# The place of ScalarE's bias copies between the exponentials of a three-bank attention loop

## The chip, the cores and the metric

One Trainium2 chip, all 8 cores, one program on each, with no exchange between the cores. The time is the device time of the slowest core in microseconds (us). TensorE multiplies matrices into PSUM, VectorE and ScalarE work on tiles, GpSimd (POOL) does small elementwise work here, SyncE (SP) issues nearly all transfers.

## What is computed

Two graph layers over 3327 nodes with 128 features. Layer 0 is a normalized graph convolution. Layer 1 is an attention with 128 channels as heads ("d") of 8 numbers each ("h"), with the adjacency matrix added twice as a bias to every head's scores:

```python
h = relu(layernorm(x));  x = x + relu((D^-1/2 (adj + I) D^-1/2 h) @ weight)
h = relu(layernorm(x))
q, k, v = (h @ W.T).reshape(128, 3327, 8)
a = einsum('dnh,dmh->dnm', q, k) * scale + adj + adj
out = einsum('dnm,dmh->dnh', softmax(a, axis=2), v)
x = x + out.reshape(n, 1024) @ Wo.T
```

Each core does 16 of the 128 heads for all nodes.

## The kernel before, in words

After layer 0 and the projections (some 230 us), the attention runs in two interleaved strands. The first finds row maxima: units of TensorE matmuls into the two X tiles, which VectorE sweeps with the adjacency rows added (`sweep`, line 610, with line 607 and a chain on POOL for the last 256 columns). There are 2 groups of 8 heads x 13 x 52 = 1352 units, and they run 76 units (`LEAD`) ahead of the second strand. After each 52 units VectorE reduces (line 584) and transposes (line 590) what was found.

The second strand makes the output. Work is cut into 364 jobs: 14 blocks of query columns (256 wide in the first and the last, 512 in the other 12) by 26 tiles of 128 keys. A job has one PSUM bank out of three (S, bank = job mod 3) and goes through 8 heads. First the adjacency tile `adj_key` is copied into the bank as the bias (line 1066 on ScalarE; line 1097 on VectorE for the last 39 jobs, from `BIAS_MOVES` = 325 on). Then for each head a matmul adds the scores into the bank (`scores`, line 1128, with `start=False`), and ScalarE takes the exponential of the bank into `prob` (`exponential`, line 1047). Nothing clears the bank between heads: queries and keys of the next head come with the negated ones of the head before, so that each matmul turns one head's scores into the next one's. Each bank's chain is serial: the matmul of head d waits for the exponential of head d-1, the bias of the next job for the eighth exponential, and the first matmul of the next job for that bias. Three banks in turn hide this.

The order is written out by hand. A "fill" f is one score matmul and its exponential; fill f belongs to bank f mod 3. The banks start 3 and 6 rounds apart (`OFF`), so that their jobs end at different fills. TensorE's program repeats one step, `ORDER` = "bx0y1": b is a group of eight O matmuls (line 1148, prob times values of fills 28 earlier, two of a job's eight quarters), x and y are the two halves of one maxima unit (line 646, or 644 for the last columns), 0 and 1 are two fills. A step thus has two fills and one unit; score matmuls and X matmuls use different rows of the array. There are 1456 steps.

ScalarE's program is the fills in order: for each f `exponential(f)`, then `turn(f)`, which issues the bias of job j+3 when job j's eighth exponential was `LATER[bank]` fills ago. Once per block it first copies O out to `o_sb` (line 1075). A bias waits (`bias_ready`) for its bank's eighth exponential and for its `adj_key` transfer, which SyncE issues four jobs ahead, after the bias five jobs back has ended.

```python
    LATER = (1, 0, 1)
                        def turn(f):
                            for late in range(2):
                                j, d = job_of(f - late)
                                if d == GH - 1 and LATER[j % 3] == late and j + 3 < BIAS_MOVES:
                                    nc.scalar.activation(*bias_ready(act, j + 3), ACT.Copy).then_inc(s_b[j % 3], 1)
...
                            exponential(f)
                            turn(f)
```

Of the kernel before, what the change touches and what calls it, by code (L numbers as in the profile page):

```python
# [10 lines left out]
def graph_layers_kernel(nc, n_nodes, n_heads_all, x_own, adj_own, adj, adj_keys, w0, wqkv, wo, ahead_behind, own_next, out):  # L11
# [44 lines left out]
    TURNED = 5  # L56
    FIRST = 28
    DEFER = 2
    LATER = (1, 0, 1)

    WARM_UP, WARM_FROM, WARM_TO = -12, 14, 110
    WARM_AT, BURST = (26, 640), 12
# [52 lines left out]
    with ExitStack():  # L115
# [288 lines left out]
        with ExitStack() as shared:  # L404
# [245 lines left out]
            with ExitStack() as c4:  # L650
# [52 lines left out]
                def job_of(f):  # L703
                    i = f // 3 - OFF[f % 3]
                    return (3 * (i // 8) + f % 3, i % 8) if i >= 0 else (-1, 0)
# [81 lines left out]
                def bias_ready(eng, j):  # L787

                    if j >= 3:
                        eng.wait_ge(s_e[j % 3], 8 * (j // 3))  # L790
                    eng.wait_ge(s_ak[j % AK], 16 * (j // AK + 1))
                    return S[j % 3][:, 0:width(j // NT)], adj_key[j % AK][:, 0:width(j // NT)]
# [67 lines left out]
                with nc.Block() as block:  # L860
# [179 lines left out]
                    def _(act):  # L1040
# [21 lines left out]
# [5 lines that stand above are left out]
# [207 lines left out]
def build_program(nc, n, f, heads, h):  # L1274
    tokens = -(-n // CORES)
    n_pad = -(-n // P) * P
    fp32 = mybir.dt.float32
    shapes = {"x_own": (n_pad, f), "adj_own": (n_pad, n_pad), "adj": (n_pad, n_pad), "adj_keys": (n_pad, n_pad), "w0": (f, f),
              "wqkv": (f, 3, CORES, heads * h // CORES), "wo": (heads, h, f), "ahead_behind": (P, 2, CORES), "own_next": (heads, 2)}
    args = [nc.dram_tensor(f"in_{k}", s, fp32, kind="ExternalInput").ap() for k, s in shapes.items()]  # L1280
    out = nc.dram_tensor("out_0", (tokens, f), fp32, kind="ExternalOutput").ap()
    graph_layers_kernel(nc, n, heads, *args, out)
# [40 lines left out]
```

## Time and profile before

| | before |
|---|---|
| median of 3 runs | 2116.63 us (2116.33 to 2117.18) |
| the profiled execution | 2114.04 us |
| its span on the slowest core (core 1) | 2112.3 us |
| spans of the eight cores | 2102.9 to 2112.3 us |

The span is the time from the first to the last instruction on a core; the profiled execution's own time is that of the whole program on the slowest core, 1.7 us more. The busy share of an engine counts time in which at least one of its instructions runs. A timeline row gives the start in us from the span's start and how long the row took; instructions of one line that follow each other are merged, with their count behind x. A group in brackets at the end of a row tells how long the engine had been idle and what released it.

### The profile page before, as it was taken

The numbers are of one execution on the slowest core, as the hardware profiler recorded it, in microseconds if no ns is written. First come the engines' busy times: TensorE is split into PE (matmuls) and PEld (weight loads), VectorE is DVE, ScalarE is ACT, GpSimd is POOL, SyncE is SP. The second block draws the span as 40 slices with busy tenths as digits, with TensorE's granted clock in tenths as the row PEclk, the third lists the DMA queues.
The fourth block names the chain that finished last, engine by engine and source line by source line (L and its number), as shares of the span: only waits on it lengthen the run. The fifth ranks groups of instructions, "written<-read, shape, count | busy, mean of one in ns | idle before, by whom it ended". The sixth has DMA issues, their size and how long they took to land. (4 is left out here: it accounts for less than half of the span.)

```text
span 2112.3 us, 46918 instructions; the slowest of 8 cores (2102.9 to 2112.3 us)
## 1 busy us (share of the span) xinstructions
PE 1881.2 (89%) x18171; PEld 547.3 (26%) x18171; DVE 1762.9 (83%) x2914; ACT 1691.5 (80%) x3366; POOL 1218.7 (58%) x1889
## 2 busy tenths in 40 slices
PE   3445238999999999999999999999999999999998
PEld 3113002332222222222222222222222222222345
DVE  5775569999999999999999999999999999991112
ACT  3103002669999999999999999999999999999874
POOL 2220635776758667676766758667676766753000
PEclk9557558999999999999999999999999999999999
DMA  9974843634344443434454675443434444332211
GB/s 295 338 271 102 132 94 79 123 106 123 106 123 115 116 122 111 125 108 123 124 132 120 141 141 137 112 125 115 117 113 119 121 113 115 112 93 56 73 44 30
DMA packets 201879, 262.16 MB, mean 124 GB/s; under 512 B 95076, under 2 KB 133405, under 8 KB 198071
## 3 DMA queue, kind: packets, MB, share of 16 engines
q1 hardware_dynamic: 200669, 256.53, 45.2%
q10 hardware_dynamic: 986, 2.63, 0.7%
q8 instruction: 142, 2.33, 0.5%
q14 instruction: 82, 0.67, 0.1%
HBM read 250.83 MB, written 8.25 MB: 123 GB/s over the span
## 5 line engine op out<-in xcount | busy, mean ns | idle before, releaser
L1047 ACT ACTIVATE prob<-S 128x512 f32<-128x512 f32 (+1 forms) x2912 | 1480.4, 564 | 102.1 <-PE S L1128 81.7
L610 DVE CUSTOM_DVE_ANT_0 swept<-X,adj_row 128x1024 f16<-128x1024 f32 x1248 | 1458.0, 1220 | 75.7 <-PE X L646 53.9
L1148 PE MATMUL O<-prob,v_pad 128*32 128x256 f32 (+1 forms) x11648 | 885.4, 376 | 5.0 <-ACT o_sb L1075 4.9
L646 PE MATMUL X<-mk,mq 40*128 40x512 f16 x2496 | 772.3, 392 | 74.7 <-DVE m_part L610 40.2
L1128 PE MATMUL S<-q_blk,k_res 60*128 60x512 f16 (+1 forms) x2912 | 804.0, 368 | 19.0 <-ACT S L1066 4.0
L569 POOL TENSOR_TENSOR sums<-sums 128x512 f32<-128x512 f32 (+4 forms) x520 | 315.6, 607 | 352.4 <-DVE sums L607 317.8
L571 POOL TENSOR_SCALAR sums<-sums 128x512 f32<-128x512 f32 (+4 forms) x520 | 364.0, 700 | 45.5
L1148 PEld LDWEIGHTS O<-prob,v_pad 128*32 128x32 f32 x11648 | 229.2, 108 | 522.5 <-issue 456.7
L574 POOL TENSOR_TENSOR sums<-sums 128x512 f32<-128x512 f32 (+3 forms) x416 | 289.0, 695 | 34.7
L646 PEld LDWEIGHTS X<-mk,mq 40*128 40x128 f16 x2496 | 155.2, 94 | 577.0 <-DVE m_part L610 379.4
L1128 PEld LDWEIGHTS S<-q_blk,k_res 60*128 60x128 f16 x2912 | 179.5, 93 | 168.4 <-ACT S L1066 73.5
L1066 ACT ACTIVATE S<-adj_key 128x512 f32<-128x512 f32 (+1 forms) x322 | 188.0, 584 | 3.4
L607 DVE TENSOR_TENSOR sums<-X,adj_end 128x1024 f32<-128x1024 f32 x104 | 127.0, 1221 | 11.4 <-PE X L644 11.4
L1097 DVE COPY S<-adj_key 128x256 f32<-128x256 f32 (+1 forms) x39 | 20.1, 516 | 138.2 <-ACT prob L1047 138.2
L1008 POOL TENSOR_SCALAR q_blk<-q_blk 24x512 f16<-24x512 f16 (+1 forms) x91 | 130.8, 1437 | 7.8
L107 POOL MEMSET ident<- 128x128 f32 x3 | 0.6, 206 | 230.0 <-POOLq L860 175.3
L287 DVE TENSOR_REDUCE deg<-row 128x1 f32<-128x3328 f32 x26 | 94.1, 3620 | 30.7 <-DMA row<-in_adj_own 30.5
L371 PE MATMUL agg<-adj_win,hn 128*128 128x512 f32 x52 | 47.4, 1020 | 68.0 <-ACT hn L260 68.0
L610 DVE DVE_READ_ACCUMULATOR2_ANT m_part<- 128x1 f32 x1248 | 103.8, 83 | 0.0
L260 ACT ACTIVATE hn<-xs,h_bias,h_scale 128x128 f32<-128x128 f32 x26 | 12.6, 498 | 98.9 <-POOL h_bias L242 98.9
L644 PE MATMUL X<-mk_end,mq 40*128 40x256 f16 x416 | 65.0, 277 | 8.6 <-DMA mk_end<-k_planes 6.9
L639 PE MATMUL X<-warm 128*128 128x512 f16 x171 | 58.3, 386 | 4.8 <-DVE m_part L610 3.5
(108 smaller groups left out, 498.4 us busy)
## 6 DMA issues: line engine op xcount, KB each, us to landing
adj_row<-in_adj SPq DMA_DIRECT2D x156, 512.0 KB, 3.9
adj_key<-in_adj_keys SPq DMA_DIRECT2D x312, 256.0 KB, 3.6
row<-in_adj_own SPq DMA_DIRECT2D x26, 1664.0 KB, 11.6
adj_end<-in_adj SPq DMA_DIRECT2D x52, 128.0 KB, 2.1
adj_key<-in_adj_keys SPq DMA_DIRECT2D x52, 128.0 KB, 2.4
mq<-q_planes SPq DMA_DIRECT2D x52, 64.0 KB
mk<-k_planes SPq DMA_DIRECT2D x18, 128.0 KB
q_blk<-q_planes SPq DMA_DIRECT2D x36, 64.0 KB
```

Of the source, the lines that this page charges most:

```text
L287: nc.vector.reduce_sum(deg[:, t:t + 1], row[t % RB][:], AX.X).then_inc(s_deg, 1)
L569: nc.gpsimd.tensor_tensor(high, high, low, ALU.subtract).then_inc(s_lx, 1)
L571: nc.gpsimd.tensor_scalar(high, high, 0.0, None, ALU.max).then_inc(s_lx, 1)
L574: nc.gpsimd.tensor_tensor(low, low, high, ALU.add).then_inc(s_lh, 1)
L607: nc.vector.tensor_tensor(sums[i % 2][:], X[u % 2][:].rearrange("p a (b m) -> p (a b) m", m=LC), adj_end[t][:].unsqueeze(1).to_broadcast(( ...
L610: nc.vector.tensor_tensor_reduce(out=swept[u % 2][:], in0=X[u % 2][:], in1=adj_row[gi % 3][:].rearrange("p (a b) -> p a b", a=2), scale=1. ...
L646: done = nc.tensor.matmul(X[u % 2][:, rg, :], mq[x % 3][base:base + XR, d, t * P:(t + 1) * P], mk[c][base:base + XR, d, :], start=True, st ...
L1008: nc.gpsimd.tensor_scalar(rows, rows, -1.0, None, ALU.mult).then_inc(s_qn, 1)
L1047: nc.scalar.activation(prob[born(j, d // 4) % QR][:, d % 4, 0:w], S[b][:, 0:w], ACT.Exp, scale=2.0).then_inc(s_e[b], 1)
L1066: nc.scalar.activation(*bias_ready(act, j + 3), ACT.Copy).then_inc(s_b[j % 3], 1)
L1128: nc.tensor.matmul(S[b][:, 0:w], k_res[base:base + KR, d // 2, s * P:(s + 1) * P], q_blk[n % 2][base:base + KR, d // 2, 0:w], start=False, ...
L1148: done = nc.tensor.matmul(O[32 * d:32 * d + 32, cols], v_pad[:, s, 4 * q + d, :], prob[born(j, q) % QR][:, d, cols], start=first, stop=Tru ...
```

## The change

ScalarE issues the bias of the next job directly behind the eighth exponential of the same bank, for all three banks. Before, it did so for bank 1 alone; in banks 0 and 2 one exponential of another bank stood between. No instruction, wait or tile is added or removed.

```diff
     FIRST = 28
     DEFER = 2
-    LATER = (1, 0, 1)
+    LATER = (0, 0, 0)
```

## Rows read from the trace of the kernel before

**Rows 1.** The page, part 1: busy time and share of the span, each engine.

```profile
PE 1881.2 (89%) x18171; PEld 547.3 (26%) x18171; DVE 1762.9 (83%) x2914; ACT 1691.5 (80%) x3366; POOL 1218.7 (58%) x1889
```

**Rows 2.** Busy by stretch: length, busy PE, PEld, DVE, ACT, POOL (count), clock, DMA, GB/s.

```profile
476.70:1870.30 1393.60, 1372.11 (x13923) 358.54 (x13922) 1339.83 (x2245) 1368.01 (x2586) 979.27 (x1486) 1.00 0.45 120
```

**Rows 3.** Timeline of ScalarE, 1001.5 to 1019.5: start, us, engine, line, operation, count.

```profile
1003.80 0.60 ACT L1066 ACTIVATE S<-adj_key 128x512 f32<-128x512 f32 x1
1004.32 2.27 ACT L1047 ACTIVATE prob<-S 128x512 f32<-128x512 f32 x4
1006.48 0.60 ACT L1066 ACTIVATE S<-adj_key 128x512 f32<-128x512 f32 x1
1007.00 4.97 ACT L1047 ACTIVATE prob<-S 128x512 f32<-128x512 f32 x9
1012.01 0.60 ACT L1066 ACTIVATE S<-adj_key 128x512 f32<-128x512 f32 x1
...
1018.32 0.60 ACT L1066 ACTIVATE S<-adj_key 128x512 f32<-128x512 f32 x1
```

**Rows 4.** Timeline of TensorE, 1002.25 to 1008.5, around the biases of banks 2, 0.

```profile
1003.41 0.64 PE L1148 MATMUL O<-prob,v_pad 128*32 128x256 f32 x8
1003.98 0.39 PE L646 MATMUL X<-mk,mq 40*128 40x512 f16 x1
...
1004.99 0.64 PE L1148 MATMUL O<-prob,v_pad 128*32 128x256 f32 x8
...
1006.10 0.64 PE L1148 MATMUL O<-prob,v_pad 128*32 128x256 f32 x8
...
1007.67 0.64 PE L1148 MATMUL O<-prob,v_pad 128*32 128x256 f32 x8
```

**Rows 5.** Timeline of ScalarE, 1012.62 to 1013.55, three queued exponentials.

```profile
1012.54 1.55 ACT L1047 ACTIVATE prob<-S 128x512 f32<-128x512 f32 x3
```

**Rows 6.** Timeline of TensorE's weight loads at two late scores, with their releasers.

```profile
1004.45 0.10 PEld L1128 LDWEIGHTS S<-q_blk,k_res 60*128 60x128 f16 x2 [0.38 <-ACT S L1066]
...
1013.17 0.09 PEld L1128 LDWEIGHTS S<-q_blk,k_res 60*128 60x128 f16 x1 [0.38 <-ACT prob L1047]
```

**Rows 7.** Timeline of TensorE, 1010.9 to 1014.7, around the bias of bank 1.

```profile
1011.00 0.64 PE L1148 MATMUL O<-prob,v_pad 128*32 128x256 f32 x8
...
1012.11 0.64 PE L1148 MATMUL O<-prob,v_pad 128*32 128x256 f32 x8
...
1012.68 0.39 PE L1128 MATMUL S<-q_blk,k_res 60*128 60x512 f16 x1
...
1013.50 0.64 PE L1148 MATMUL O<-prob,v_pad 128*32 128x256 f32 x8
```

**Rows 8.** Timelines of ScalarE in three short stretches: single exponentials ahead of biases.

```profile
1002.69 0.59 ACT L1047 ACTIVATE prob<-S 128x512 f32<-128x512 f32 x1
...
1003.31 0.60 ACT L1047 ACTIVATE prob<-S 128x512 f32<-128x512 f32 x1
...
1011.38 0.59 ACT L1047 ACTIVATE prob<-S 128x512 f32<-128x512 f32 x1
```

**Rows 9.** Line 1066 by itself from 476 to 1890: count, ns min/median/max, first and last start.

```profile
L1066 ACT ACTIVATE S<-adj_key x290: 594/597/637, 478.5 to 1884.2; 128x512 f32<-128x512 f32 x145
```

**Rows 10.** Timelines in the first block: two sweeps of VectorE, a pair of exponentials.

```profile
442.61 1.22 DVE L610 CUSTOM_DVE_ANT_0 swept<-X,adj_row 128x1024 f16<-128x1024 f32 x1
...
443.75 1.22 DVE L610 CUSTOM_DVE_ANT_0 swept<-X,adj_row 128x1024 f16<-128x1024 f32 x1
...
443.50 0.66 ACT L1047 ACTIVATE prob<-S 128x256 f32<-128x256 f32 x2 [0.47 <-PE S L1128]
```

**Rows 11.** The page, part 6: DMA issues, KB each, median us to landing.

```profile
adj_key<-in_adj_keys SPq DMA_DIRECT2D x312, 256.0 KB, 3.6
```

**Rows 12.** VectorE by line: its reductions and transpositions (count, busy, mean ns, idle before).

```profile
L584 DVE TENSOR_REDUCE m_full<-m_part 128x16 f32<-128x176 f32 x26 | 8.6, 331 | 7.5 <-POOL m_part L577 7.5
L590 DVE STREAM_TRANSPOSE m_tr<-m_pln 128x64 f16<-128x64 f16 x26 | 6.3, 241 | 2.8 <-POOL m_pln L545 2.8
```

## The prediction

> **What bounds the kernel now.** First the shares of the span: TensorE 89%, VectorE 83%, ScalarE 80% [rows 1]. These are means over unlike stages, so next the busy table of the long middle stretch, 476.70 to 1870.30: in 1393.60 us TensorE is busy 1372.11, ScalarE 1368.01, VectorE 1339.83, at full granted clock [rows 2]. Three engines look full, and only the order of single instructions tells which one waits. I number the fills (one score matmul and its exponential each) 0 to 23 within a set of 24, so that a set is 12 steps of TensorE with two fills each, and three bias copies. A bank's eighth exponentials are fills 7 (bank 1), 17 (bank 2) and 21 (bank 0), and its next score is three fills later: 10, 20 and 24.
>
> ScalarE's timeline shows the set: the stretch from the bias at 1003.80 to the one at 1018.32 is one set, 14.52 us [rows 3]. The runs of exponentials tell the banks apart: the bias ahead of 4 is bank 2's, the one ahead of 9 bank 0's, the one at 1012.01 bank 1's, with the other 11 behind it. TensorE's timeline shows the steps, each begun by a group of eight O matmuls: a plain one takes 1004.99 to 1006.10, 1.11 us [rows 4]. In plain steps ScalarE waits for scores: after bank 1's bias three queued exponentials take 1.55 us, and less the 0.60 of one that is (1.55-0.60)/2 = 0.48 us from start to start [rows 5], while nine in a plain run take 4.97, (4.97-0.60)/8 = 0.55 us [rows 3], which is half a step. So TensorE sets the plain step.
>
> Three steps in each set are longer, and the extra is the subject of the change. Bank 2: score 20 should start with the X matmul at 1003.98, but its weight load stands at 1004.45 and was released by the bias; the step runs 1003.41 to 1004.99, 1.58 [rows 4, 6]. Bank 0's step looks the same, 1006.10 to 1007.67, 1.57 [rows 4]. Bank 1, whose bias already stands right behind its eighth exponential, is different: score 10 starts at 1012.68, 0.57 behind its O group as in a plain step (1003.98-1003.41); it is score 11 that is late (1013.17), released by an exponential, and the step takes 1012.11 to 1013.50, 1.39 [rows 6, 7]. Together 9 x 1.11 + 1.58 + 1.57 + 1.39 = 14.53, the set. So a late bias costs 0.47 and a direct one 0.28.
>
> **The change, part by part.** Nothing is added or removed: in banks 0 and 2 one bias each per set changes place with one exponential (fills 18 and 22).
>
> Cost on ScalarE. Today's bank-2 bias starts at 1003.80, 0.49 after an exponential of another bank that began at 1003.31 [rows 3, 8], still inside that one's 0.60. Bank 1's starts at 1012.01, 0.63 after its own eighth exponential at 1011.38 (0.59 long), so only after its end [rows 3, 8]. The next exponential follows 0.52 after the late bias (1004.32) and 0.53 after the direct one (1012.54) [rows 3, 5]. A move thus costs ScalarE 0.63+0.53-0.49-0.52 = 0.15 us. It is hidden as long as ScalarE catches up, at 0.48 against 0.55 per exponential.
>
> By the Trainium skill (ScalarE: Activation LUTs, What ACT_TABLE_LOAD costs) back-to-back ACTIVATEs overlap by about 93 ns; a dependent bias gives that overlap up, 0.19 us per set for two, which speaks against this change and by an estimate from that figure would be some 18 us over 97 sets if ScalarE were the bound. The rows agree about the overlap (0.10 and none).
>
> Bank 2, gain. Its eighth exponential begins at 1002.69 [rows 8]. With bank 1's pitches the bias runs 1003.32 to 1003.92 and, with the 0.05 from today's bias end (1003.80+0.60) to its score (1004.45), would release score 20 at 1003.97, just before its place beside the X at 1003.98: no wait. Fill 18 goes to 1003.85 and ends at 1004.44; score 21, in the same bank, waits for that. In bank 1 the next O group starts 1013.50-1011.38 = 2.12 after the eighth exponential; here that is 1004.81 instead of 1004.99. Gain 0.18.
>
> Bank 0, gain. It comes only four exponentials later, before ScalarE has caught up. In bank 1's pattern the fourth exponential after the bias starts at 12.54+3x0.48 = 13.97, 1.96 after the bias; for bank 0's eighth (fill 21) that is 1005.28, 0.47 after the O group at 1004.81, where a plain eighth stands 1011.38-1011.00 = 0.38 behind the O group that follows its score [rows 7, 8]. So fill 21 is 0.09 late, and the lateness passes through bias and fill 22 to score 25 (score 24 waits some 0.09 too, under the same cover). The O group after it starts at 1005.28+2.12 = 7.40, with 0.01 for the slightly longer queued exponential 7.41, instead of 1007.67. Gain of both by then: 0.26, so bank 0 adds only 0.08; its step takes 1.50.
>
> The new set is 9 x 1.11 + 1.39 + 1.39 + 1.50, 14.27 instead of 14.53, 0.26 less. The stretch has 290 wide biases [rows 9], 97 sets: 97 x 0.26 = **25 us**. The bounds of bank 0: nothing gained, 97 x 0.18 = 17.5; as cheap as bank 1, 97 x (0.18+0.19) = 36. I take 0.08, as the lateness follows from rows of the same pattern.
>
> The first block gives nothing: with 256 columns its steps are set by sweeps of VectorE that follow each other without a gap (442.61, 443.75), and ScalarE idles 0.47 before a pair [rows 10]. The units end with step 1276, job 319, and from job 325 on the copies are VectorE's and don't move; between them lie about four moved biases, and without sweeps ScalarE may be the bound there: at 0.15 each, 0.6 us at most.
>
> Queues passed: a bias also waits for its adj_key transfer, now half a microsecond sooner. SyncE issues it four jobs ahead, some 4 x 4.84 = 19 us, and landing takes 3.6 [rows 11]. It waits for biases itself, and these end earlier. ScalarE's rare copy of O stands ahead of an even fill; where the bias now comes before it, that adds no instruction. POOL is not passed.
>
> VectorE's price is the unknown. It sweeps one unit per step, 1.14 us from start to start [rows 10] against a plain step of 1.11, and recovers in the long steps, which are now shorter. It also does one reduction (0.331) and one transposition (0.241) per 52 units [rows 12]. Bounds: no cost, since its 1339.83 busy us are 29 below the 1368.6 that the stretch would still have; or all of both put on the path, 0.57 x 23 in the stretch = 13 us back. I take none, as the busy row is nearest, and the longer steps still give 0.28+0.28+0.39 = 0.95 us per set against 12 x 0.03.
>
> The profiled execution took 2114.04 for a span of 2112.3, 2.6 under the median of 2116.63. It would come to 2114.04-25 = 2089; from the median, 2091.5.
>
> **The rivals.** (1) Bank 0 gains nothing, as ScalarE is further behind than I work out: 2116.6-17.5 = 2099. (2) ScalarE catches up in four fills and bank 0 costs what bank 1 does: 2080.5. (3) VectorE takes over in the steps of its reductions and transpositions: 2091.5+13 = 2104.5. For it: 96% busy in the stretch; against it: it waits for X right after each long step. (4) Slower: ScalarE is the true bound, and the overlap given up lands on the path in each set: 2 x 0.15 x 97 = 29, 2145.5. It decides if exponentials in plain runs already follow each other at their least pitch. For it: 98% busy; against it: 0.55 against 0.48, and bank 1's step, which has that very order, is the shortest of the three. The Trainium skill's rule on overlap, cited above, is this rival. (5) The wait only moves from score 20 to score 21 (and 24 to 25) at full length: no change, 2116.6. Against it: bank 1, again.
>
> **How the numbers follow.** About 0.2% is what a measurement of this kernel can tell from no change. Forecast 0.62, (1) 0.11, (2) 0.09, (3) 0.10, (4) 0.04, (5) 0.04. Faster are the forecast and (1) to (3): 0.92; no change 0.04; slower 0.04. The range 2079 to 2102 holds the forecast, (1), (2) and a part of (3).
>
> **What would show it.** Right: sets of about 14.26 us instead of 14.52; three long steps of 1.39, 1.39 and 1.50; scores 20 and 24 released at or near their X, scores 21 and 25 by an exponential; biases that start 0.63 behind an exponential. Wrong: a long step of 1.57 in bank 0 (1), of 1.39 (2), X weight loads that wait for sweeps in plain steps (3), plain steps over 1.11 us with ScalarE gapless (4).

## The result, and the profile after

| | before | changed |
|---|---|---|
| median | 2116.63 us | 2092.64 us |
| ratio to before | | 0.9875 (95% interval 0.9845 to 0.9904) |
| the profiled execution | 2114.04 us | 2092.85 us |
| its span (slowest core) | 2112.3 us (core 1) | 2091.1 us (core 7) |

The medians are 24.0 us apart, where 25 was worked out. Some executions of any kernel of this study run longer on one die, at a lower granted clock; all medians, times and ratios here leave these out.

The page of the changed kernel, part 1, and from part 5 the weight loads of the score matmuls (line, engine, operation, count, busy us, mean ns of one, idle time just before, and what ended most of it); below it, the same weight loads on the page of the kernel before:

```profile
PE 1869.1 (89%) x18171; PEld 565.9 (27%) x18171; DVE 1764.6 (84%) x2914; ACT 1669.7 (80%) x3366; POOL 1218.8 (58%) x1889
...
L1128 PEld LDWEIGHTS S<-q_blk,k_res 60*128 60x128 f16 x2912 | 208.1, 93 | 167.6 <-ACT prob L1047 109.4
```

```profile
L1128 PEld LDWEIGHTS S<-q_blk,k_res 60*128 60x128 f16 x2912 | 179.5, 93 | 168.4 <-ACT S L1066 73.5
```

The busy shares of [rows 1] are almost the same: from them alone nobody could tell what changed. The releaser of the score weight loads tells it. The weight loads' side of TensorE sat idle for 167.6 us just ahead of them, and exponentials ended 109.4 of that; in the kernel before it was 168.4 us, and the largest part, 73.5, was ended by biases.

ScalarE's timeline of the changed kernel, one set:

```profile
1011.93 0.59 ACT L1047 ACTIVATE prob<-S 128x512 f32<-128x512 f32 x1
1012.55 0.60 ACT L1066 ACTIVATE S<-adj_key 128x512 f32<-128x512 f32 x1
1013.09 2.04 ACT L1047 ACTIVATE prob<-S 128x512 f32<-128x512 f32 x4
1015.16 0.60 ACT L1066 ACTIVATE S<-adj_key 128x512 f32<-128x512 f32 x1
1015.70 5.25 ACT L1047 ACTIVATE prob<-S 128x512 f32<-128x512 f32 x10
1020.99 0.60 ACT L1066 ACTIVATE S<-adj_key 128x512 f32<-128x512 f32 x1
1021.52 5.25 ACT L1047 ACTIVATE prob<-S 128x512 f32<-128x512 f32 x10
1026.81 0.60 ACT L1066 ACTIVATE S<-adj_key 128x512 f32<-128x512 f32 x1
```

It answers to [rows 3]. From bank 2's bias to its next is 1026.81-1012.55 = 14.26 us instead of 14.52. The bias stands 0.62 behind its eighth exponential and 0.03 after that one's end, so the overlap is gone in bank 2 too. The four exponentials ahead of bank 0's bias take (2.04-0.60)/3 = 0.48 each: ScalarE had no pause there, it was still behind.

TensorE's timeline around the same two biases, and below it the weight loads of the late scores with their releasers:

```profile
1012.65 0.64 PE L1148 MATMUL O<-prob,v_pad 128*32 128x256 f32 x8
...
1013.72 0.39 PE L1128 MATMUL S<-q_blk,k_res 60*128 60x512 f16 x1
1014.04 0.64 PE L1148 MATMUL O<-prob,v_pad 128*32 128x256 f32 x8
...
1015.15 0.64 PE L1148 MATMUL O<-prob,v_pad 128*32 128x256 f32 x8
1015.72 0.39 PE L646 MATMUL X<-mk,mq 40*128 40x512 f16 x1
1015.82 0.39 PE L1128 MATMUL S<-q_blk,k_res 60*128 60x512 f16 x1
...
1016.33 0.39 PE L1128 MATMUL S<-q_blk,k_res 60*128 60x512 f16 x1
1016.65 0.64 PE L1148 MATMUL O<-prob,v_pad 128*32 128x256 f32 x8
```

```profile
1013.72 0.09 PEld L1128 LDWEIGHTS S<-q_blk,k_res 60*128 60x128 f16 x1 [0.39 <-ACT prob L1047]
...
1016.33 0.09 PEld L1128 LDWEIGHTS S<-q_blk,k_res 60*128 60x128 f16 x1 [0.40 <-ACT prob L1047]
```

These answer to [rows 4, 6]. Bank 2's step is 1012.65 to 1014.04, 1.39 instead of 1.58; bank 0's is 1015.15 to 1016.65, 1.50 instead of 1.57. In both, the score that ends the step late is now the second one (21, 25), and an exponential releases it. Bank 0's first score, 24, starts 0.10 behind its X.

The busy table for the stretch with the same work as in [rows 2], from the first score of block 1 to that of block 12 (length, then busy time and count of TensorE, its weight loads, VectorE, ScalarE and GpSimd, granted clock, DMA share, GB/s):

```profile
481.00:1850.00 1369.00, 1359.65 (x13924) 378.03 (x13924) 1341.94 (x2245) 1345.94 (x2585) 979.33 (x1486) 1.00 0.45 122
```

It takes 1369.0 us against 1393.6, 24.6 less, with the same 2245 instructions on VectorE, busy for 2.1 us more. So the gain lies in this stretch.

### The profile page after: what moved, and what is told of

It reads as the page before. It is cut to its first block and busy times, and to the rows that moved or that the text cites. A ratio compares the mean times of both kernels' runs of the same rounds, so it can differ in the third digit from the quotient of the medians.

```text
span 2091.1 us, 46918 instructions; the slowest of 8 cores (2076.6 to 2091.1 us)
## 1 busy us (share of the span) xinstructions
PE 1869.1 (89%) x18171; PEld 565.9 (27%) x18171; DVE 1764.6 (84%) x2914; ACT 1669.7 (80%) x3366; POOL 1218.8 (58%) x1889
## 5 line engine op out<-in xcount | busy, mean ns | idle before, releaser
L1047 ACT ACTIVATE prob<-S 128x512 f32<-128x512 f32 (+1 forms) x2912 | 1431.3, 564 | 91.3 <-PE S L1128 79.1
L1128 PE MATMUL S<-q_blk,k_res 60*128 60x512 f16 (+1 forms) x2912 | 878.8, 368 | 1.8 <-issue 0.7
L646 PE MATMUL X<-mk,mq 40*128 40x512 f16 x2496 | 752.4, 392 | 74.3 <-DVE m_part L610 40.5
L646 PEld LDWEIGHTS X<-mk,mq 40*128 40x128 f16 x2496 | 148.2, 94 | 575.3 <-DVE m_part L610 350.6
L1128 PEld LDWEIGHTS S<-q_blk,k_res 60*128 60x128 f16 x2912 | 208.1, 93 | 167.6 <-ACT prob L1047 109.4
```

Source lines behind the costliest of these rows:

```text
L646: done = nc.tensor.matmul(X[u % 2][:, rg, :], mq[x % 3][base:base + XR, d, t * P:(t + 1) * P], mk[c][base:base + XR, d, :], start=True, st ...
L1047: nc.scalar.activation(prob[born(j, d // 4) % QR][:, d % 4, 0:w], S[b][:, 0:w], ACT.Exp, scale=2.0).then_inc(s_e[b], 1)
L1128: nc.tensor.matmul(S[b][:, 0:w], k_res[base:base + KR, d // 2, s * P:(s + 1) * P], q_blk[n % 2][base:base + KR, d // 2, 0:w], start=False, ...
```

## The experiments

The theory: a late bias adds 0.47 us to a step, because the next score waits for the bias itself; a direct one 0.28, because the next exponential starts behind it; a direct one four exponentials behind another direct one 0.39, because ScalarE has not caught up. Rivals are named in the expectations.

**Bank 2 alone, bank 0 alone, all late.** Three settings of the same line, run together; the kernel before had a median of 2113.64 us beside them.

```diff
-    LATER = (0, 0, 0)
+    LATER = (1, 0, 0)      bank 2 alone
+    LATER = (0, 0, 1)      bank 0 alone
+    LATER = (1, 1, 1)      all late
```

> Only bank 2's bias stands directly behind its eighth exponential (with bank 1's); bank 0's is late again. Theory (a late bias adds 0.47 us to a step, a direct one 0.28, a direct one four fills behind another direct one 0.39): long steps of 1.39, 1.39 and 1.57, a set of 14.34, 97 x 0.18 = 18 us below the kernel before, about 2099. Rival A (what counts is the number of moved biases, each worth the same): half of the 24 us, about 2105. Rival B (bank 2's move did it all): 2092.6.

> Only bank 0's bias is moved, bank 2's is late as before. Theory: bank 0's bias then finds ScalarE caught up, so its step is 1.39 and not the 1.50 that it takes with both moved; the set is 14.34 and the time about 2099, as for bank 2 alone, and the two single gains add to more than both moves together (36 against 24). Rival A (each move worth the same): about 2105. Rival C (bank 0's step is 1.50 by its own place in the set): 97 x 0.08 = 7 below before, about 2109.

> All three biases late, bank 1's too, which was direct in both kernels. Theory: bank 1's step goes from 1.39 to 1.57, the set to 14.70, and the time to 97 x 0.18 = 18 above the kernel before, about 2135. Rival (bank 1's step is short for another reason, such as its place in the set): no change against before, 2117.

Bank 2 alone took 2095.97 us, ratio 0.9920 (0.9897 to 0.9943), 17.7 below the kernel before. The steps of banks 2 and 0 on TensorE:

```profile
1011.55 0.64 PE L1148 MATMUL O<-prob,v_pad 128*32 128x256 f32 x8
1012.94 0.64 PE L1148 MATMUL O<-prob,v_pad 128*32 128x256 f32 x8
1014.05 0.64 PE L1148 MATMUL O<-prob,v_pad 128*32 128x256 f32 x8
1015.63 0.64 PE L1148 MATMUL O<-prob,v_pad 128*32 128x256 f32 x8
```

1.39 for bank 2 and 1.58 for bank 0, as the theory says. Bank 0 alone took 2094.29 us, ratio 0.9901 (0.9872 to 0.9930), 19.4 below. The same two steps:

```profile
1007.08 0.64 PE L1148 MATMUL O<-prob,v_pad 128*32 128x256 f32 x8
1008.65 0.64 PE L1148 MATMUL O<-prob,v_pad 128*32 128x256 f32 x8
1009.76 0.64 PE L1148 MATMUL O<-prob,v_pad 128*32 128x256 f32 x8
1011.14 0.64 PE L1148 MATMUL O<-prob,v_pad 128*32 128x256 f32 x8
```

1.57 and 1.38. This is what tells the theory from rivals B and C: bank 0's own place costs nothing extra, its step is 1.50 only when bank 2's bias was direct too. The two gains of 18 and 19 do not add up to 24, as rival A would have them add; by the steps they are 0.19 each when alone, and 0.26 together. By the totals alone rival A is not out: half of the gain would be a ratio of 0.9938, which is above the interval of bank 0 alone but inside that of bank 2 alone. The steps decide.

With all biases late, two executions took 2131.51 and 2129.34 us, 16 to 18 above the 2113.64 of before, where 18 was expected; there is no interval for them, so the step has to decide. Bank 1's step on TensorE's timeline:

```profile
1018.13 0.64 PE L1148 MATMUL O<-prob,v_pad 128*32 128x256 f32 x8
1019.70 0.64 PE L1148 MATMUL O<-prob,v_pad 128*32 128x256 f32 x8
```

The step is 1.57 instead of 1.39 [rows 7]. So bank 1 was not short by its place in the set; the order made it so.

**Starts spread evenly.** The banks start 2 and 5 rounds apart, and banks 1 and 2 change their place in a round, so that the eighth exponentials are 8 fills apart each time.

```diff
-            OFF = (0, 3, 6)
+            OFF = (0, 2, 5)
+            PLACE = (0, 2, 1)
...
-                    return 8 * (j - b) + 3 * (OFF[b] + d) + b
+                    return 8 * (j - b) + 3 * (OFF[b] + d) + PLACE[b]
...
-                    i = f // 3 - OFF[f % 3]
-                    return (3 * (i // 8) + f % 3, i % 8) if i >= 0 else (-1, 0)
+                    b = PLACE[f % 3]
+                    i = f // 3 - OFF[b]
+                    return (3 * (i // 8) + b, i % 8) if i >= 0 else (-1, 0)
```

> All biases direct, and the banks' starts shifted so that the eighth exponentials are 8, 8 and 8 fills apart instead of 10, 4 and 10. Theory: each bias finds ScalarE caught up, three long steps of 1.39, a set of 14.15, 97 x 0.11 = 11 below the changed kernel, about 2082. Rival D (the 1.50 has another cause than the distance of four fills): no change against it, 2092.6. Rival E (VectorE, whose own pace is 12 x 1.144 and some 0.13 for reductions and transpositions, 13.86 per set, takes part of it): between 2082 and 2092, with X weight loads waiting for sweeps.

It took 2080.40 us, ratio 0.9834 (0.9807 to 0.9860). ScalarE's timeline (the new lines move the numbers by two):

```profile
1001.58 0.60 ACT L1068 ACTIVATE S<-adj_key 128x512 f32<-128x512 f32 x1
1002.12 4.15 ACT L1049 ACTIVATE prob<-S 128x512 f32<-128x512 f32 x8
1006.30 0.60 ACT L1068 ACTIVATE S<-adj_key 128x512 f32<-128x512 f32 x1
1006.84 4.16 ACT L1049 ACTIVATE prob<-S 128x512 f32<-128x512 f32 x8
1011.03 0.60 ACT L1068 ACTIVATE S<-adj_key 128x512 f32<-128x512 f32 x1
1011.57 4.15 ACT L1049 ACTIVATE prob<-S 128x512 f32<-128x512 f32 x8
1015.75 0.60 ACT L1068 ACTIVATE S<-adj_key 128x512 f32<-128x512 f32 x1
```

A set is 1015.75-1001.58 = 14.17 us, and its O groups show three long steps of 1.39 (one is 1001.68 to 1003.07):

```profile
1001.68 0.64 PE L1150 MATMUL O<-prob,v_pad 128*32 128x256 f32 x8
1003.07 0.64 PE L1150 MATMUL O<-prob,v_pad 128*32 128x256 f32 x8
```

Rival D falls: the 0.11 of bank 0 was the distance of four fills. Of rival E nothing is seen in the set, which is as long as the theory has it. As no run of the changed kernel stood beside it, both were run once more side by side:

> The kernel with starts 8, 8 and 8 fills apart once more, beside the changed kernel on the same chip. Theory: three long steps of 1.39, sets of 14.16, 97 x 0.10 = 10 below the changed kernel. Rival D (evenly spaced starts gain nothing, and the two runs so far differ by their chips): equal.

> The changed kernel, as the measure for the one above: 0.988 of the kernel before, sets of 14.26.

The even starts gave 0.9825 (0.9792 to 0.9858), the changed kernel 0.9875 (0.9824 to 0.9927) of the kernel before. The two ratios are 0.005 apart, 10.6 us of 2114.4, as expected, but these intervals overlap. That even starts are faster rests on the step lengths, on two runs with nearly the same ratio, and on the executions themselves: 2078.1 to 2081.1 us with even starts, 2086.1 to 2093.6 for the changed kernel beside them. It is the fastest kernel here that does the whole computation.

**Shorter biases.** Is the extra the time that ScalarE spends on the bias, or a latency of the wait? Behind the first three, ScalarE's biases copy 384 or 256 columns instead of 512, in either order. The first score matmul of such a job overwrites its bank, so the adjacency bias is left out of the scores.

```diff
-                    return S[j % 3][:, 0:width(j // NT)], adj_key[j % AK][:, 0:width(j // NT)]
+                    part = min(384, width(j // NT)) if BIAS_MOVES > j >= 3 else width(j // NT)
+                    return S[j % 3][:, 0:part], adj_key[j % AK][:, 0:part]
...
-                                             start=False, stop=True, skip_group_check=True).then_inc(s_s[b], 1)
+                                             start=BIAS_MOVES > j >= 3 and d == 0, stop=True, skip_group_check=True).then_inc(s_s[b], 1)
```

> The changed kernel once more, as the measure for the other runs of this call: 24 below the kernel before, sets of 14.26 with long steps of 1.39, 1.39 and 1.50.

> The changed order, but each of ScalarE's biases behind the first three copies 384 columns instead of 512, and the first score matmul of a job overwrites its bank: the adjacency bias is left out of the scores, the instructions and their order stay. Theory (the extra of a direct bias is the time that ScalarE spends on it, as the exponential behind it starts that much later): 128 columns fewer at 0.83 ns each take 0.11 from each of the three extras, long steps of 1.28, 1.28 and 1.39, a set of 13.93, 97 x 0.33 = 32 below the changed kernel. Rival F (the extra is a latency of the wait, whatever the bias's length): no change against the changed kernel.

> The same shortened biases, without adjacency bias in the scores, in the order of the kernel before (late in banks 0 and 2). Theory (a late bias's extra is the time until its end, so it shrinks by the same 0.11): long steps of 1.28 in bank 1, 1.47 in banks 2 and 0, a set of 14.20, 31 below the kernel before. Rival F: as the kernel before.

> The changed order with biases of 256 columns, without adjacency bias in the scores. By ScalarE and TensorE alone the long steps would be 1.18, 1.18 and 1.29, a set of 13.63 and 61 below the changed kernel, 2032. Theory with VectorE's own pace as the next bound (12 x 1.144 and 0.13, 13.86 per set): 97 x 0.40 = 39 below the changed kernel, 2054, and plain steps over 1.11 in which X weight loads wait for sweeps. Rival F: no change.

The changed kernel took 2087.56 us beside 2112.53 of before, ratio 0.9877 (0.9861 to 0.9894). Biases of 384 columns in the changed order took 2060.25, 27 below it. The O groups show the steps of bank 2 and bank 0:

```profile
1006.46 0.64 PE L1149 MATMUL O<-prob,v_pad 128*32 128x256 f32 x8
1007.75 0.64 PE L1149 MATMUL O<-prob,v_pad 128*32 128x256 f32 x8
1008.85 0.64 PE L1149 MATMUL O<-prob,v_pad 128*32 128x256 f32 x8
1010.25 0.64 PE L1149 MATMUL O<-prob,v_pad 128*32 128x256 f32 x8
```

1.29 and 1.40, against the expected 1.28 and 1.39: a bias shorter by 0.10 (0.50 instead of 0.60) shortens each step by as much. In the late order the ratio to the kernel before is 0.9891 (0.9857 to 0.9925), 27 of its median, and the two late steps are 1.47:

```profile
1003.61 0.64 PE L1149 MATMUL O<-prob,v_pad 128*32 128x256 f32 x8
1005.08 0.64 PE L1149 MATMUL O<-prob,v_pad 128*32 128x256 f32 x8
1006.19 0.64 PE L1149 MATMUL O<-prob,v_pad 128*32 128x256 f32 x8
1007.66 0.64 PE L1149 MATMUL O<-prob,v_pad 128*32 128x256 f32 x8
```

Rival F falls in both orders. Both totals miss by some 4 us while the steps agree. A part has a name: once, at a change of block, TensorE's first score waits for the maxima to be loaded into q_blk, 1.6 us on the profiled core in the changed order and 3.8 in the late one. How much of the two totals this makes is not shown; with two executions 7 us apart (2056.77 and 2063.72) the first total is not known to 4 us either.

With 256 columns the time is 2041.26, 46 below the changed kernel where 39 was expected. Bank 2's bias stands at 999.91, 1013.78 and 1027.51. The first set takes 13.87, and one of VectorE's transpositions lies in it; the second, without one, takes 13.73. The 13.86 expected was a mean of such sets. It is VectorE that sets both, its sweeps following each other at 1.14 to 1.15 with no pause, and twelve of them take 13.73. The fences show bank 2's biases on ScalarE's timeline, two sweeps on VectorE's, a row of the view of TensorE's waits (us in total, times, longest), and TensorE's O groups and busy row around that wait:

```profile
999.91 0.39 ACT L1067 ACTIVATE S<-adj_key 128x256 f32<-128x256 f32 x1
...
1013.78 0.39 ACT L1067 ACTIVATE S<-adj_key 128x256 f32<-128x256 f32 x1
...
1027.51 0.39 ACT L1067 ACTIVATE S<-adj_key 128x256 f32<-128x256 f32 x1
```

```profile
1005.23 1.22 DVE L610 CUSTOM_DVE_ANT_0 swept<-X,adj_row 128x1024 f16<-128x1024 f32 x1
...
1006.37 1.22 DVE L610 CUSTOM_DVE_ANT_0 swept<-X,adj_row 128x1024 f16<-128x1024 f32 x1
```

```profile
PE S L1129 <- DMA q_blk<-maxima: 5.1, 1, 5.1
```

```profile
1203.28 1.08 PE L1149 MATMUL O<-prob,v_pad 128*32 128x256 f32 x8
...
1205.26 1.08 PE L1149 MATMUL O<-prob,v_pad 128*32 128x256 f32 x8
```

```profile
1203.00:1207.00 4.00, 4.00 (x25) 0.67 (x24) 2.47 (x4) 2.60 (x6) 1.87 (x7) 0.50 0.79 248
```

So with the 0.28 nearly gone VectorE is next, 0.4 to 0.5 us per set below the changed kernel. The two profiled executions are 44.2 us apart. Of these, 39.2 lie between the first and the last O copy (487.8 to 2020.2 here, 492.4 to 2064.0 in the changed kernel beside it), and 4.6 ahead of the first, in stages that the edit hardly touches (the cores of the changed kernel spread there from 482.5 to 492.4). The late load of the maxima works against them, by more than its 5.1 us of waiting: after the wait the granted clock is 0.50, the lower of its two levels (1.2 GHz), and the next steps take 1.98 us (1203.28 to 1205.26) instead of 1.14. Five steps take 14.76 us there (1196.26 to 1211.02) instead of 5 x 1.14, so wait and lower clock cost the profiled core some 9 us. So elsewhere the stretch gained more than the 39 expected; why stays open.

## Why the prediction was right, and where a term was off

- **What bounds the kernel.** Three long steps per set, 0.47 for a late bias and 0.28 for a direct one: right. All late gives three of 1.57, even starts three of 1.39.
- **Bank 2's gain of 0.18.** Measured 1.58-1.39 = 0.19. Score 20 needs no wait any more, score 21 takes its place as the late one, but at 0.28 and not at full length: rival 5 is out.
- **Bank 0's gain of 0.08.** Measured 1.57-1.50 = 0.07; score 24 waits 0.10 where 0.09 was worked out. That the lateness comes from the four fills' distance was argued then; bank 0 alone (1.38) and even starts (1.39) show it. Rivals 1 and 2 are out by this.
- **The count.** 97 sets x 0.26 = 25; the stretch is 24.6 shorter and the medians differ by 24.0. The 290 biases of [rows 9] are counted to 1890; up to the stretch's end at 1870.30 there are 287, 96 sets, which makes no difference that could be seen.
- **ScalarE's cost.** The overlap given up is real (0.03 after the end instead of 0.10 before it), and hidden, so rival 4 is out: ScalarE's price shows only as bank 0's missing 0.11. The Trainium skill (ScalarE: Activation LUTs, What ACT_TABLE_LOAD costs) states an overlap of about 93 ns for back-to-back ACTIVATEs; the trace agrees with its 0.10, and the 18 us estimated from that figure for a ScalarE at its bound do not appear.
- **VectorE's cost taken as none.** Right for this change: plain steps stayed at 1.11 (1014.04 to 1015.15). Read by its words alone, the sign of rival 3 is there, X weight loads that wait for sweeps in plain steps; but it was there before the change too (648 of them from 600 to 1800, 603 after), under a step of the same 1.11, so it tells nothing. Biases of 256 columns show that VectorE's pace, 13.73 to 13.87 per set, is the next bound.
- **The copies of O, passed over.** The prediction counted no instruction for them and put no time. TensorE's O groups now wait 8.1 us in all for line 1075 where they waited 4.9, at most 1.0 us at a time instead of 0.6. These 3 us are inside the 24.6.
- **The term that was off.** The profiled execution was to take 2089 and took 2092.85. The O copies place the difference: the first stood at 492.1 in the kernel before and at 496.7 in this one, on another core. Those 4.6 us belong to the stages before the first copy, where the forecast has the change gain nothing, and which vary between cores: the eight of the kernel before have that copy at 483.9 to 492.1, the eight of this one at 483.0 to 496.7. A sum against one profiled execution has that much looseness; the medians have less.

## What to carry to other kernels

When two or three engines are all 95% busy in a stretch, measure the repeating step itself: its plain length, its long ones, and the releaser of the one late instruction in each. If one bank, head or tile already runs in the order that a change would give to all, its step is the best price list there is, provided that the engine has recovered when the next one comes: check the distance between them, and try to spread such events evenly.

## What was not expected

The gap between the first and the second of two close events is worth more than half as much as the order of each (0.11 us against 0.19): moving the banks' starts, with no instruction added or removed, gave another 0.09 to 0.10 us per set (14.17 instead of 14.26). And a single transfer tends to come late as the loop gets faster, that of the maxima of the next block. In the kernel before, one core of eight waits there, 0.3 us; in the three profiled executions of the changed kernel a core waits between nothing and 2.0, with even starts 1.4 to 3.0 on all eight cores of the first run, with biases of 256 columns up to 5.1. The profile names the transfer only in some of these, and the pace of the loop is not all of it: with biases of 256 columns some cores do not wait. Such a wait costs more than it lasts where the granted clock falls after it, as the steps of 1.98 show.
